# An RWKV-6 layer with its MLP on eight cores: one addition given to a DMA, and three reorderings of z, squares, residual and an MLP pair

## The chip, the cores and the metric

The kernel runs on 8 cores of one Trainium2 chip, each with its own two batch rows and nothing shared between cores. The time is device microseconds of the slowest core, and the number that is predicted is the median over several executions.

## The reference

The input x has shape 16 x 512 x 256; a core has 2 x 512 tokens of 256 channels.

```
xn  = layernorm(x)
out = x + attn(xn) + ffn(xn)

attn: xs = xn shifted by one token;  xx = xs - xn
      m  = tanh((xn + xx*maa_x) @ w1), five ranks of 32
      x_f = xn + xx*(maa_f + m_f @ w2_f)            f = w, k, v, r, g
      r, k, v = x_r @ W_r, x_k @ W_k, x_v @ W_v;    g = silu(x_g @ W_g)
      d = exp(-exp(decay + tanh(x_w @ dw1) @ dw2))
      per head of 16:  y_t = r_t (S + u k_t v_t);   S = S*d_t + k_t v_t
      return (groupnorm(y)*gamma + beta) * g @ W_o
ffn:  h = layernorm(xn)*gamma + beta                (h is called z in the kernel)
      return xn + 0.5*(silu(h @ fc1 + b1) @ fc2 + b2)
```

## The kernel before

A core works through four units of 256 tokens. While unit s is in its recurrence and MLP (the state stage), unit n = s + 1 goes through its mixing and projections, and unit q = s - 1 gets its norm, gate and output. Every engine (PE, DVE, ACT, POOL, SP) has one instruction list written out by hand, in the order in which it runs; semaphores tie the lists. PSUM is a ring of seven banks, and `tiles()` lists which result takes the next bank: a result that takes a bank waits until the one seven places earlier has been read out (`bank_free`). So `tiles()` decides what waits for whom.

What the change touches, by the names in the code:

- **Mixing**, `scale_mix(n, f)` (L1213) multiplies `mixed[f]` by xx on DVE. Then xn is added, for some inputs by DVE (`add_early`, L1218), for the others by an accumulating DMA that POOL issues (`add_xn`, L444). `mixed_up` is the matching wait of the readers. The buffers are `mixed0` for W, `mixed1` K, `mixed2` V, `mixed3` R, `mixed4` G. W's reader is `decay_rank` on PE (L527, L528); behind it stands `rises` (L610), the products of keys and values.
- **Rises**: ACT reads the odd half of PE's rises (`odd_rises`, L951), DVE adds the even half (`even_rises`, L1317), and DVE scans over them (`scan`, L1326). `times_r` (L1336) multiplies states by r, four times in a unit, and `sum_y` (L638) sums each on PE.
- **Inside a block of eight tokens**: `scores` (L569) on PE, then `inside_first` on DVE (L1270 to L1282), which reads the three score banks: sc0, then sc1 by L1274, then sc2 by L1277.
- **Mixes**: `mixes(n)` (L514) on PE fills four banks, and ACT reads them out in `mix` (L879).
- **MLP**: `z_turn` (L490) transposes z on PE, ACT reads it out as hT and hT_hi (`z`, L865, four instructions), DVE takes their difference (`split_z`, L1158), and `mlp_in(u, f)` (L474) makes a pair of 128-wide MLP columns out of hT_hi and hT_lo, read out by ACT's `mlp_silu` (L994).
- **Output**: `add_out` (L1196) and `residual` (L1182; L1189 for unit 0) on DVE; `squares` (L965) on ACT for the group variance. `vx` (L935) are ACT's four masked copies of the values, which the rises read.

Of the kernel before, what the change touches and what calls it, by code (L numbers as in the profile page):

```python
# [32 lines left out]
W_, K_, V_, R_, G_ = range(MIX)  # L33
# [19 lines left out]
MIXES = ["mv", "mw", "mk", "mr"]  # L53
FCS = [f"fc{f}" for f in range(0, FT, 2)]
# [7 lines left out]
def tiles():  # L62

    def of(u, *names):
        return [(name, u) for name in names]

    last = UNITS - 1
    order = of(0, "xn", "w1", *MIXES, "v") + of(1, "xn") + of(0, "td", "mg", "dw", "k", "r")
    order += of(1, "w1") + of(0, "g") + of(1, *MIXES) + of(2, "xn") + of(0, *SCORES, "kt", "vt", "z")
    order += of(1, "v", "td") + of(0, *RISES) + of(1, "k", "mg", "dw", "r")  # L70
    order += of(0, FCS[0]) + of(1, "g") + of(0, *FCS[1:3]) + of(2, "w1") + of(0, FCS[3]) + of(1, "z") + of(0, EARLY[0]) + of(1, *SCORES) + of(1, "kt", "vt")
    for s in range(1, last):
        n, q = s + 1, s - 1
        if s > 1:
            order += of(s, "kt", "vt")
        order += of(n, *MIXES) + of(s, FCS[0], *RISES, FCS[1]) + of(q, "var") + of(s, FCS[2])
        if n < last:
            order += of(n + 1, "xn")
        order += of(s, FCS[3])
        if q == 0:  # L80
            order += of(q, EARLY[1])
        order += of(n, "v", "td", "k") + of(q, "rstd") + of(n, "mg", "dw", "r") + of(q, *OUTS) + of(n, "g", "z")
        if n < last:
            order += of(n + 1, "w1")
        order += of(n, *SCORES)
    s, q = last, last - 1
    order += of(s, "kt", "vt", FCS[0]) + of(q, "var") + of(s, *RISES, *FCS[1:]) + of(q, "rstd")
    return order + of(q, *OUTS) + of(s, "var", "rstd")
# [23 lines left out]
def time_mix_and_mlp(nc, x, vectors, time_maa_w1, time_maa_w2, decay_w1, decay_w2, w_proj, w_o,  # L112
                     fc1_q, fc1_s, fc2_q, fc2_s, fc2_b, out):
    ctx = ExitStack()
    with ctx:
# [215 lines left out]
        def mixed_up(eng, n, f):  # L331

            if f == G_ and n < 2:
                eng.wait_ge(g_mixed, n + 1)
            elif f == G_:
                eng.wait_ge(mix_added[f], (n - 1) * 16)
            elif n == 0 or n == 1 and f in (V_, W_):
                eng.wait_ge(mix_ready, n * (COUNT - 1) + order(f))
            else:
                eng.wait_ge(mix_added[f], (n - (f in (V_, W_))) * 16)  # L340

        block = ctx.enter_context(nc.Block())

# [55 lines left out]
        @block.gpsimd  # L399
        def _(pool):  # L400
            tt = nc.gpsimd.tensor_tensor


            nc.gpsimd.memset(ident[:], 0.0).then_inc(built, 1)
            pool.wait_ge(built, 1)
            nc.gpsimd.affine_select(out=ident[:], in_=ident[:], compare_op=ALU.not_equal, fill=1.0, base=0,
                                    pattern=[[-1, P]], channel_multiplier=1).then_inc(ident_ready, 1)
            nc.gpsimd.memset(minus_half[:], -0.5)
            nc.gpsimd.memset(minus_one[:], -1.0)
            nc.gpsimd.memset(one[:], 1.0)  # L410
            nc.gpsimd.memset(eps_sb[:], EPS)
            nc.gpsimd.memset(xnT[:, :, 0:1], 0.0)
            nc.gpsimd.memset(gather[:, :, :], 0.0)
            nc.gpsimd.memset(grow[:, :, 0:1], 0.0).then_inc(consts_ready, 1)
            pool.wait_ge(consts_ready, 1)

            linked = [0]

            def link(ins):

                linked[0] += 1
                ins.then_inc(norm_step, 1)
                pool.wait_ge(norm_step, linked[0])

            def layer_norms(part):

                pool.wait_ge(moments_ready, part + 1)
                t = X_PARTS[part]
                mean, var, v = x_mom[:, t, 0], x_mom[:, t, 1], ln[:, :, t]
                tt(v[:, LN_NEG], mean, minus_one[:, t], ALU.mult)  # L430
                link(tt(v[:, LN_TMP], var, eps_sb[:, t], ALU.add))
                link(tt(v[:, LN_S1], v[:, LN_TMP], minus_half[:, t], ALU.pow))
                tt(v[:, LN_B1], v[:, LN_NEG], v[:, LN_S1], ALU.mult).then_inc(ln_ready, 1)
                link(tt(v[:, LN_TMP], v[:, LN_S1], var, ALU.mult))
                link(tt(v[:, LN_TMP2], v[:, LN_TMP], v[:, LN_S1], ALU.mult))
                link(tt(v[:, LN_TMP], v[:, LN_TMP2], eps_sb[:, t], ALU.add))
                link(tt(v[:, LN_TMP2], v[:, LN_TMP], minus_half[:, t], ALU.pow))
                link(tt(v[:, LN_S2], v[:, LN_TMP2], v[:, LN_S1], ALU.mult))
                tt(v[:, LN_SR], v[:, LN_S1], one[:, t], ALU.add)
                tt(v[:, LN_B2], v[:, LN_NEG], v[:, LN_S2], ALU.mult).then_inc(ln2_ready, 1)  # L440

            def add_xn(n, f):
                pool.wait_ge(mix_scaled, n * COUNT + order(f))
                nc.gpsimd.dma_start(mixed[f][:, :, :], xnT[:, :, tok(n, 1)], accum_op=ALU.add).then_inc(mix_added[f], 16)  # L444

            layer_norms(0)
            layer_norms(1)
            pool.wait_ge(ident_ready, 1)
            spread_perm = perm[:, :].rearrange("p (a h x i l) -> p x l a h i", a=CT, h=HT, x=2, i=2, l=2)
            packed_perm = ident[:, :].rearrange("p (a i x l h) -> p x l a h i", a=CT, h=HT, x=2, i=2, l=2)  # L450
            for x in range(2):
                for lo in range(2):
                    nc.gpsimd.tensor_copy(spread_perm[:, x, lo], packed_perm[:, x, lo])
            pool.wait_ge(heads_summed, 1)
            nc.gpsimd.tensor_copy(head_ones[:, :].rearrange("p (i h) -> p i h", h=HT),
                                  same_head[:].unsqueeze(1).to_broadcast([P, J8, HT]))
            for i in range(STRIPES):
                last = nc.gpsimd.tensor_copy(gather[:, i, i * HT:(i + 1) * HT], same_head[:])
            last.then_inc(gathers_ready, 1)
            layer_norms(2)  # L460
            for f in MIX_ORDER[2:-1]:
                add_xn(1, f)
            for n in range(2, UNITS):
                for f in MIX_ORDER:
                    add_xn(n, f)

        @block.tensor
        def _(pe):
# [290 lines left out]
            keys_by_token(1)  # L759
            values_by_token(1)  # L760
            sum_y(0, 2)
            sum_y(0, GROUPS - 1)
            for s in range(1, UNITS - 1):
                n, q = s + 1, s - 1
                if s > 1:
                    keys_by_token(s)
                    values_by_token(s)
                mixes(n)
                mlp_in(s, 0)
                rises(s)  # L770
                mlp_in(s, 2)
                group_var(q)
                mlp_in(s, 4)
                if n + 1 < UNITS:
                    xn_turn(n + 1)
                mlp_in(s, 6)
                if q == 0:
                    early_mlp(1)
                project(n, V_, "v")
                decay_rank(n)  # L780
                sum_y(s, 0)
                project(n, K_, "k")
                group_rstd(q)
                decay_out(n)
                sum_y(s, 1)
                project(n, R_, "r")
                sum_y(s, 2)
                output(q, 0)
                sum_y(s, 3)
                output(q, 1)  # L790
                project(n, G_, "g")
                z_turn(n)
                if n + 1 < UNITS:
                    rank(n + 1)
                scores(n)
# [26 lines left out]
        def _(act):  # L822
# [239 lines left out]
            for s in range(1, UNITS - 1):  # L1062
                n, q = s + 1, s - 1
                keys_by_token(s)
                values_by_token(s)
                for f in MIX_ORDER[:-1]:
                    mix(n, f)
                if s == 1:
                    squares(q)
                mlp_silu(s, 0)  # L1070
                odd_rises(s)
                grows(s)
                mlp_silu(s, 2)
# [16 lines left out]
                second_norm(n)  # L1090
                residual(q)
                gates(n)
                squares(s)
                z(n)
                if n + 1 < UNITS:
                    rank(n + 1)
            u = UNITS - 1
# [17 lines left out]
        def _(dve):  # L1115
# [315 lines left out]
            levels(0)  # L1431
            scale_mix(1, V_)
            add_early(1, V_)
            scale_mix(1, W_)
            add_early(1, W_)
            for f in MIX_ORDER[2:-1]:
                scale_mix(1, f)
            inside_first(0)
            split_fc1()
# [10 lines left out]
            inside_last(0)  # L1450
            levels(1)
            times_r(0, 2)
            times_r(0, GROUPS - 1)
            split_z(1)
            carry_over(1)
            for s in range(1, UNITS - 1):
                n, q = s + 1, s - 1
# [18 lines left out]
                levels(n)  # L1476
                y_out(s)
                add_out(q)
                split_z(n)
                residual(q)  # L1480
            u = UNITS - 1
            q = u - 1
            inside_first(u)
# [67 lines left out]
```

## Time and profile before

| | |
|---|---|
| median of 3 runs | 186.9 us (186.69 to 187.31) |
| the profiled execution | 185.75 us |
| its span on the slowest core, core 0 | 183.9 us |
| spans of the other cores | 181.7 to 182.8 us |
| mean granted TensorE clock | 0.972 on core 0, 0.981 on core 6, 0.991 on the others |
| busy share of the span (core 0) | PE 90%, DVE 83%, ACT 62%, POOL 19% |

The span runs from a core's first to its last instruction; the profiled execution's own time is 1.85 us longer. All times below are us from the start of core 0's span, unless another core is named. A busy share is a mean over stages with different limits, so the places where units meet are read one by one.

### The profile page before, as it was taken

How to read it: one execution, taken by the hardware profiler on the slowest of the kernel's cores; microseconds unless marked ns; L12 is line 12 of the kernel's file. 1: busy time of each engine (PE TensorE's matmuls, PEld its weight loads, DVE VectorE, ACT ScalarE, POOL GpSimd, SP SyncE). 2: the span in 40 equal slices, each digit the busy share in tenths (PEclk: the TensorE clock that was granted, in tenths of full speed). 3: DMA queues.
4: the chain of work that ended last, by engine and by line, in shares of the span. 5: the costliest groups of instructions: out<-in, count | busy, mean ns of one | idle time of the engine just before them, and what ended most of it. 6: DMA issues, size and time to landing. Idle time of an engine off the chain costs nothing.

```text
span 183.9 us, 4036 instructions; the slowest of 8 cores (181.7 to 183.9 us)
## 1 busy us (share of the span) xinstructions
PE 165.3 (90%) x1602; PEld 126.6 (69%) x1602; DVE 153.5 (83%) x263; ACT 114.8 (62%) x233; POOL 34.3 (19%) x67
## 2 busy tenths in 40 slices
PE   7669896979898967999999859999999979999993
PEld 6446682657877635997667548966778779966782
DVE  3399999999999999999989596999991299995542
ACT  3329689989975564987484857888810868930100
POOL 2649693230000000640020006400200000000000
PEclk9999999999999999999999966999999996999999
DMA  5899991080000000391030013910040010000011
GB/s 102 242 261 276 280 346 56 4 114 7 0 0 0 0 4 0 46 160 29 0 57 6 2 57 46 161 28 0 0 61 0 0 61 0 4 0 0 5 57 57
DMA packets 9523, 11.62 MB, mean 63 GB/s; under 512 B 960, under 2 KB 8992, under 8 KB 9248
## 3 DMA queue, kind: packets, MB, share of 16 engines
q1 hardware_dynamic: 6240, 8.21, 15.2%
q0 software_dynamic: 3264, 3.15, 12.0%
q8 instruction: 13, 0.21, 0.5%
q14 instruction: 6, 0.05, 0.1%
HBM read 7.16 MB, written 1.05 MB: 45 GB/s over the span
## 4 chain that ended last, share of the span: by engine, by line
PE 55%; DVE 15%; issue 3%; ACT 2%; DVEq 0%; ACTq 0%
PE ring L474 19%; PE ring L669 14%; PE y_ps L638 6%; DVE z_buf L1336 5%; PE ring L677 4%; PE ring L610 3%; PE ring L514 2%; PE ring L651 1%; DVE start L1326 1%; DVE fc_sb L1173 1%; PE ring L569 1%; PE ring L540 1%; PE ring L527 1%; ACT vx L935 1%; PE ring L490 1%
## 5 line engine op out<-in xcount | busy, mean ns | idle before, releaser
L1336 DVE TENSOR_TENSOR z_buf<-start,rk 128x2048 f32<-128x2048 f32 x16 | 35.9, 2286 | 0.1
L444 POOL DMA_DIRECT2D mixed<-xnT x12 | 14.9, 1763 | 88.8 <-DVE mixed L1213 88.8
L669 PE MATMUL ring<-fc_sb,y 128*128 128x256 f32 x128 | 29.7, 383 | 0.6 <-ACT y L994 0.6
L669 PEld LDWEIGHTS ring<-fc_sb,y 128*128 128x128 f32 x128 | 23.6, 190 | 5.3 <-issue 1.2
L879 ACT ACTIVATE mixed<-ring,vec 128x256 f32<-128x256 f32 x40 | 15.6, 490 | 8.2 <-PE ring L514 7.0
L474 PE MATMUL ring<-hT_hi,fc_hi 128*128 128x256 f32 x64 | 20.6, 322 | 0.0
L474 PE MATMUL ring<-hT_lo,fc_hi 128*128 128x256 f32 x64 | 19.1, 298 | 0.0
L474 PE MATMUL ring<-hT_hi,fc_lo 128*128 128x256 f32 x64 | 19.0, 297 | 0.0
L638 PE MATMUL y_ps<-z_buf,gather 128*32 128x256 f32 x256 | 16.9, 385 | 1.4 <-DVE z_buf L1336 1.4
L994 ACT ACTIVATE y<-ring,vec 128x256 f32<-128x256 f32 x32 | 13.5, 486 | 5.6 <-PE ring L474 5.5
L474 PEld LDWEIGHTS ring<-hT_hi,fc_hi 128*128 128x128 f32 x64 | 13.1, 205 | 2.7 <-issue 2.2
L1213 DVE TENSOR_TENSOR mixed<-mixed,xx 128x512 f32<-128x512 f32 x20 | 13.2, 687 | 0.6 <-ACT mixed L879 0.6
L474 PEld LDWEIGHTS ring<-hT_lo,fc_hi 128*128 128x128 f32 x64 | 13.2, 207 | 0.1
L474 PEld LDWEIGHTS ring<-hT_hi,fc_lo 128*128 128x128 f32 x64 | 13.1, 205 | 0.0
L638 PEld LDWEIGHTS y_ps<-z_buf,gather 128*32 128x32 f32 x256 | 6.8, 109 | 9.1 <-DVE z_buf L1336 3.2
L935 ACT ACTIVATE vx<-ring,here 128x512 f32<-128x512 f32 x16 | 9.8, 708 | 0.9 <-PE ring L593 0.9
L569 PE MATMUL ring<-e,head_ones 128*64 128x256 f32 (+2 forms) x64 | 9.0, 414 | 1.5 <-DVE e L1250 1.5
L1317 DVE SCALAR_TENSOR_TENSOR start<-ring,parity,start 128x128 f32<-128x128 f32 x32 | 8.6, 342 | 1.8 <-ACT start L951 1.8
L610 PE MATMUL ring<-vx,kt_sb 32*32 32x128 f32 x512 | 8.3, 304 | 1.8 <-ACT y L994 1.0
L514 PE MATMUL ring<-m_sb,w_sb 32*128 32x256 f32 x64 | 5.5, 466 | 4.4 <-DVE p L1274 3.9
L1326 DVE TENSOR_TENSOR_SCAN start<-grow,start 128x1056 f32<-128x1056 f32 x4 | 9.3, 2326 | 0.2
L958 ACT ACTIVATE g_sb<-ring 128x512 f32<-128x512 f32 x4 | 2.4, 597 | 10.9 <-PE ring L474 10.9
(151 smaller groups left out, 362.0 us busy)
## 6 DMA issues: line engine op xcount, KB each, us to landing
mixed<-xnT POOLq DMA_DIRECT2D x12, 256.0 KB, 5.1
y<-fc_q SPq DMA_DIRECT2D x1, 1024.0 KB, 11.5
y<-fc_s SPq DMA_DIRECT2D x1, 1024.0 KB, 15.8
fc_sb<-fc_q SPq DMA_DIRECT2D x1, 1024.0 KB, 15.5
sc<-fc_s SPq DMA_DIRECT2D x1, 1024.0 KB, 13.9
out<-resid SPq DMA_DIRECT2D x3, 256.0 KB, 2.1
x_sb<-x SPq DMA_DIRECT2D x2, 256.0 KB, 3.7
x_sb<-x SPq DMA_DIRECT2D x1, 512.0 KB, 9.5
```

The costliest lines, as they stand in the source:

```text
L444: nc.gpsimd.dma_start(mixed[f][:, :, :], xnT[:, :, tok(n, 1)], accum_op=ALU.add).then_inc(mix_added[f], 16)
L474: last = nc.tensor.matmul(ring[0:rows, AT[name, u] % RING, part], w, m, start=start, stop=stop)
L569: last = nc.tensor.matmul(ring[rows, AT[name, n] % RING, at:at + width], head_ones[:], e[:, a], start=True, stop=True)
L610: last = nc.tensor.matmul(to, kt_sb[tokens, t, keys], vx[tokens, :, t, keys], start=True, stop=True)
L638: last = nc.tensor.matmul(y_ps[rows, g // 2], gather[:, k], z[:, i * 2 + lo, a], start=(k == 0), stop=(k == STRIPES - 1))
L669: last = nc.tensor.matmul(out, y1[q % 2][:, f, t * P:(t + 1) * P], fc2_sb[:, f], start=(f == 0), stop=(alone and f == FT - 1))
L879: last = activation(mixed[f][:, a], pair(TILE_OF[f], n)[:, a], ACT.Identity, bias=vec[:, k:k + 1])
L935: last = activation(vx[:, i].rearrange("p t c -> p (t c)"), bank("vt", u), ACT.Copy, scale=here[:, i:i + 1])
L994: last = activation(y1[u % 2][:, f + k], pair(f"fc{f}", u)[:, k], ACT.Silu, bias=vec[:, FC1B + f + k:FC1B + f + k + 1])
L1213: tt(m, m, xx[n % 2][:, :, :], ALU.mult).then_inc(mix_scaled, 1)
L1326: nc.vector.tensor_tensor_scan(s, grow[:, :, :].rearrange("p l i -> p (l i)"), s, 0.0, ALU.mult, ALU.add).then_inc(scan_done, 1)
L1336: tt(z_of(u, g)[:, :, :, :], start[:, g * lanes:(g + 1) * lanes, 0:BLOCKS].unsqueeze(3).to_broadcast([P, lanes, BLOCKS, STEP]), rk[u % 2][ ...
```

## The change

Four edits:

1. For unit 1, DVE no longer adds xn to the mixed W: `add_early(1, W_)` is gone and POOL issues `add_xn(1, W_)` ahead of K and R. Readers of W wait for the DMA.
2. Between units 0 and 1, DVE's `split_z(1)` moves between the last two `times_r`, and PE's `mlp_in(1, 0)` between the last two `sum_y` of unit 0, ahead of `mixes(2)`. Its bank comes ahead of the four mix banks in `tiles()`, and ACT's `mlp_silu(1, 0)` ahead of the mixes.
3. At the end of each loop pass (s = 1 and 2), ACT runs `z(n)` ahead of `squares(s)`.
4. There too, DVE runs `residual(q)` ahead of `split_z(n)`.

```
@@ tiles()
-        if s > 1:
-            order += of(s, "kt", "vt")
-        order += of(n, *MIXES) + of(s, FCS[0], *RISES, FCS[1]) + of(q, "var") + of(s, FCS[2])
+        if s == 1:
+            order += of(s, FCS[0]) + of(n, *MIXES)
+        else:
+            order += of(s, "kt", "vt") + of(n, *MIXES) + of(s, FCS[0])
+        order += of(s, *RISES, FCS[1]) + of(q, "var") + of(s, FCS[2])
@@ mixed_up()
-            elif n == 0 or n == 1 and f in (V_, W_):
+            elif n == 0 or n == 1 and f == V_:
...
-                eng.wait_ge(mix_added[f], (n - (f in (V_, W_))) * 16)
+                eng.wait_ge(mix_added[f], (n - (f == V_)) * 16)
@@ POOL
-            for f in MIX_ORDER[2:-1]:
+            for f in MIX_ORDER[1:-1]:
                 add_xn(1, f)
@@ PE
             sum_y(0, 2)
+            mlp_in(1, 0)
             sum_y(0, GROUPS - 1)
...
-                mlp_in(s, 0)
+                if s > 1:
+                    mlp_in(s, 0)
@@ ACT
+                if s == 1:
+                    mlp_silu(s, 0)
                 for f in MIX_ORDER[:-1]:
                     mix(n, f)
                 if s == 1:
                     squares(q)
-                mlp_silu(s, 0)
+                else:
+                    mlp_silu(s, 0)
...
                 gates(n)
+                z(n)
                 squares(s)
-                z(n)
@@ DVE
-            scale_mix(1, W_)
-            add_early(1, W_)
-            for f in MIX_ORDER[2:-1]:
+            for f in MIX_ORDER[1:-1]:
                 scale_mix(1, f)
...
             times_r(0, 2)
+            split_z(1)
             times_r(0, GROUPS - 1)
-            split_z(1)
...
                 add_out(q)
+                residual(q)
                 split_z(n)
-                residual(q)
```

DVE before, where units 1 and 2 meet (s = 1): the output additions of unit 0, z's split, the residual of unit 0, and the first reads of unit 2's scores.

```order
L1196 SCALAR_TENSOR_TENSOR resid0<-ring,resid0 128x256 x2
L1158 TENSOR_TENSOR hT_lo<-hT,hT_hi 128x512
L1182 TENSOR_TENSOR resid0<-resid0,b2_sb 128x512
L1189 TENSOR_TENSOR resid0<-resid0,early_sb 128x512
L1270 TENSOR_TENSOR y_sb0<-ring,v_sb0 128x512
L1271 TENSOR_TENSOR p1<-ring,v_sb0 128x256
L1274 TENSOR_TENSOR p2<-ring,v_sb0 128x512
```

DVE at the same place in the changed kernel (its lines are numbered a few higher).

```order
L1203 SCALAR_TENSOR_TENSOR resid0<-ring,resid0 128x256 x2
L1189 TENSOR_TENSOR resid0<-resid0,b2_sb 128x512
L1196 TENSOR_TENSOR resid0<-resid0,early_sb 128x512
L1165 TENSOR_TENSOR hT_lo<-hT,hT_hi 128x512
L1277 TENSOR_TENSOR y_sb0<-ring,v_sb0 128x512
L1278 TENSOR_TENSOR p1<-ring,v_sb0 128x256
L1281 TENSOR_TENSOR p2<-ring,v_sb0 128x512
```

The two residual additions stand ahead of the split, which waits for ACT; what follows the split is the same.

DVE before at unit 1's mixing: V scaled and added, W scaled and added, K and R scaled, then the first reads of unit 0's scores.

```order
L1213 TENSOR_TENSOR mixed2<-mixed2,xx1 128x512
L1218 TENSOR_TENSOR mixed2<-mixed2,xnT 128x512
L1213 TENSOR_TENSOR mixed0<-mixed0,xx1 128x512
L1218 TENSOR_TENSOR mixed0<-mixed0,xnT 128x512
L1213 TENSOR_TENSOR mixed1<-mixed1,xx1 128x512
L1213 TENSOR_TENSOR mixed3<-mixed3,xx1 128x512
L1270 TENSOR_TENSOR y_sb0<-ring,v_sb0 128x512
```

POOL's first DMAs in the changed kernel; before, the list began with the K row.

```order
L446 DMA mixed0<-xnT 128x2x256
L446 DMA mixed1<-xnT 128x2x256
L446 DMA mixed3<-xnT 128x2x256
L446 DMA mixed2<-xnT 128x2x256
L446 DMA mixed0<-xnT 128x2x256
```

Nothing else is added: the `mixed0` addition left DVE's list, and one `mixed0` row joined POOL's.

## Rows read from the trace of the kernel before

**Rows 1.** Spans and mean granted TensorE clock, two of the cores

```profile
core 0: 183.9 us, clock 0.972
core 4: 182.8 us, clock 0.991
```

**Rows 2.** Chain that ended last (start us, length us, what): one DVE piece

```profile
69.61 0.61 DVE p L1274
```

**Rows 3.** DVE in order of time (start us, busy us), units 0 and 1

```profile
33.41 0.68 DVE L1213 TENSOR_TENSOR mixed<-mixed,xx 128x512 f32<-128x512 f32 x1
34.13 0.69 DVE L1218 TENSOR_TENSOR mixed<-mixed,xnT 128x512 f32<-128x512 f32 x1
34.73 1.29 DVE L1213 TENSOR_TENSOR mixed<-mixed,xx 128x512 f32<-128x512 f32 x2
41.74 2.15 DVE L1317 SCALAR_TENSOR_TENSOR start<-ring,parity,start 128x128 f32<-128x128 f32 x8
```

**Rows 4.** POOL's DMAs that add xn: first issue, its landing, all twelve

```profile
35.74 1.40 POOL L444 DMA_DIRECT2D mixed<-xnT  x1 [6.43 <-DVE mixed L1213]
mixed<-xnT POOLq DMA_DIRECT2D x1, 256.0 KB, 4.1
DMA to landing us min/median/max: 3.8/5.1/7.5
```

**Rows 5.** PE and ACT in order of time, unit 0's rises

```profile
37.10 0.40 PE L527 MATMUL ring<-mixed,dw_sb 128*64 128x256 f32 x1 [0.33 <-DVE p L1271]
38.99 1.89 PE L610 MATMUL ring<-vx,kt_sb 32*32 32x128 f32 x128 [0.80 <-DVE p L1277]
...
40.76 1.64 ACT L951 ACTIVATE start<-ring,parity 128x256 f32<-128x256 f32 x4 [0.72 <-PE ring L610]
```

**Rows 6.** DVE, PE, ACT in order of time, between units 0 and 1

```profile
70.13 1.22 DVE L1277 TENSOR_TENSOR p<-ring,v_sb 128x1024 f32<-128x1024 f32 x1
...
70.36 1.15 PE L514 MATMUL ring<-m_sb,w_sb 32*128 32x256 f32 x16 [1.25 <-DVE p L1274]
73.21 1.89 PE L610 MATMUL ring<-vx,kt_sb 32*32 32x128 f32 x128
...
71.49 3.03 ACT L879 ACTIVATE mixed<-ring,vec 128x256 f32<-128x256 f32 x8 [3.50 <-PE ring L514]
```

**Rows 7.** DVE, ACT, PE of core 0 in order of time, between units 1 and 2

```profile
101.28 0.75 DVE L1196 SCALAR_TENSOR_TENSOR resid<-ring,resid 128x256 f32<-128x256 f32 x2
103.94 0.69 DVE L1158 TENSOR_TENSOR hT_lo<-hT,hT_hi 128x512 fp32r<-128x512 f32 x1 [1.91 <-ACT hT_hi L865]
105.88 0.68 DVE L1270 TENSOR_TENSOR y_sb<-ring,v_sb 128x512 f32<-128x512 f32 x1
...
101.46 0.63 ACT L965 ACTIVATE y_sq<-y_sb 128x512 f32<-128x512 f32 x1 [0.71 <-PE ring L474]
105.03 2.42 ACT L935 ACTIVATE vx<-ring,here 128x512 f32<-128x512 f32 x4 [0.30 <-PE ring L593]
...
107.64 2.09 PE L514 MATMUL ring<-m_sb,w_sb 32*128 32x256 f32 x16 [2.65 <-DVE p L1274]
112.52 2.36 PE L610 MATMUL ring<-vx,kt_sb 32*32 32x128 f32 x128
```

**Rows 8.** PE of core 1 in order of time, between units 1 and 2

```profile
108.46 1.15 PE L514 MATMUL ring<-m_sb,w_sb 32*128 32x256 f32 x16 [2.65 <-DVE p L1274]
...
111.31 1.89 PE L610 MATMUL ring<-vx,kt_sb 32*32 32x128 f32 x128
```

**Rows 9.** Core 0 by stretch: busy us of PE, PEld, DVE, ACT, POOL, then PEclk

```profile
107.60:109.00 1.40, 1.36 (x12) 1.31 (x16) 1.40 (x3) 0.00 (x0) 0.00 (x0) 0.50 0.07 23
```

**Rows 10.** DVE, ACT, PE in order of time, between units 2 and 3

```profile
148.67 1.22 DVE L1277 TENSOR_TENSOR p<-ring,v_sb 128x1024 f32<-128x1024 f32 x1
...
146.97 2.42 ACT L935 ACTIVATE vx<-ring,here 128x512 f32<-128x512 f32 x4 [0.29 <-PE ring L593]
...
150.17 2.20 PE L610 MATMUL ring<-vx,kt_sb 32*32 32x128 f32 x128 [1.00 <-ACT y L994]
```

## Prediction, made blind

> **What bounds the kernel now.** I read the spans of the cores first [rows 1]: the profile is core 0's, the slowest at 183.9 us, and the next one is core 4 at 182.8. Core 0 ran longer at the lower clock than the others (0.972 against 0.991), so part of its lead is clock and not work. The chain of waits comes second. It consists of long PE pieces inside a unit and of DVE where two units meet: one of its DVE pieces is the second read of the scores at 69.61, on which PE's mixes wait [rows 2]. So I read the three meeting places and the stretch at 33 to 44 us, engine by engine in order of time. At each I ask which engine ends the wait, and what ends it once that engine is faster.
>
> **Edit 1, xn added to W by DMA.** Gain on DVE: the addition at 34.13 goes, and the step from the W multiply at 33.41 to the K multiply at 34.73 shrinks from 1.32 us to the 0.6 that one multiply takes when two follow each other, so 0.7 us [rows 3]. The cost is a wait on PE. The W multiply ends at 34.1. POOL began its first DMA at 35.74, 0.35 after the K multiply ended at 35.4, and that DMA landed 4.1 us after its issue [rows 3, 4]. W's takes that first place: issue 34.45, landing at about 38.5. Its reader started at 37.10 [rows 5]; it now starts 1.4 us later, near 38.55. Queued behind it on PE are the rises. They started at 38.99, after waiting for DVE's third score read; with the reader's four pairs taking 1.0 us (38.99 less 0.80 of waiting less 37.10 is 1.09, with their tail) they start at 39.55 instead, 0.55 late. ACT follows: its first odd copy began at 40.76 [rows 5] and moves to 41.3, done 0.5 later at 41.8. DVE, which reached the even additions at 41.74 [rows 3] and would now reach them at 41.0, waits for ACT until 41.85. So DVE is 0.1 us later than before at the scan, not 0.7 earlier. Both bounds come from the landings of the twelve DMAs, 3.8 to 7.5 us [rows 4]: at 3.8 DVE is 0.2 early, at 7.5 it is 3.5 late. I take 4.1, because that is the only DMA of the twelve that is the first one issued by an idle POOL beside the same DVE work, and W's becomes just that. K and R are issued about as early as before or one issue (1.4 us) later and are read after 40.8, so they cost nothing; if they landed late, the K product behind the rises would wait.
>
> The Trainium skill, page "DMA: Bandwidth & Descriptors" (Anatomy of one DMA — SWDGE (gpsimd) path), fits a POOL-issued DMA as about 2.0 us plus its bytes over 436 GB/s. For 256 KB that is an estimate of 2.6 us. The trace disagrees: none of its twelve took under 3.8. By the page W would land at 37.1, in time for its reader.
>
> **Edit 2, the MLP pair between two state sums.** PE has a gap of 1.25 us here, which ends with the mixes at 70.36 [rows 6]. The pair that followed the mixes (73.21 less 70.36 less 1.15, so 1.7 us) now runs ahead of it. But it takes a bank ahead of the four mixes, and so the last mix bank is now the one that held sc2, not sc1. The mixes then wait for DVE's third score read (70.13, busy 1.22, ending at 71.35) where they waited for the second [rows 6]. With the 0.1 from edit 1 they start at 71.6, 1.2 later. The rises before came after mixes and pair, at 73.21. Now nothing stands between, but the rises' last bank is that of the first mix, which ACT must have read. ACT started its mixes 1.13 after PE and takes 0.75 for each of the four (3.03 for eight instructions) [rows 6]: 71.6 + 1.13 + 0.85 = 73.6. So the rises start at about 73.65, 0.45 late. With edit 1 at either of its ends this sum is 0.15 or 3.85 late. From here to the next meeting place PE runs without a wait that the chain shows, so a delay at the rises is a delay of everything. The split itself costs DVE nothing new: its 0.6 us stands ahead of the last multiply by r and not behind it. **Edits 1 and 2 together: 0.45 us lost.**
>
> **Edits 3 and 4 between units 1 and 2.** DVE finishes the output additions at 102.03 and then waits 1.91 us for ACT's last hT_hi; the split starts at 103.94, the two residual additions follow, and the score reads start at 105.88 [rows 7]. In the new order the residual additions (105.88 less the split's end at 104.55, 1.33 us) fill the wait and end at about 103.4. ACT no longer runs the squares first (101.46 to 101.99, and it waited 0.71 before them), so z is ready at 103.35 or earlier [rows 7]. The split runs 103.4 to 104.0, and the reads start at 104.0: 1.9 us earlier. Bounds: nothing, if z came as late as before with all else late too; 1.9, the whole wait. I take 1.9, since both halves of it are known rows. PE's mixes, which waited 2.65 us for the second read and started at 107.64 [rows 7], start at 105.75.
>
> The rises get less of it, as ACT becomes the bound. On a core at full clock they come 2.85 us after the mixes (108.46 to 111.31 on core 1) [rows 8]. They need two of ACT's mixes (the bank of their last is that of the second mix), and ACT is at its masked copies until 107.45 [rows 7], as before. The two mixes take it to 108.95. So the rises start at 109.0, where core 1's distance gives 107.64 + 2.85 = 110.5: **1.5 us gained at full clock**, 0.4 of the 1.9 being left in ACT's queue. The squares, moved behind z, are wanted only by the variance after the next MLP pair, and cost nothing.
>
> Core 0 has more to win. After the wait its granted clock stood at 0.50 [rows 9], the 1.2 GHz level; its mixes took 2.09 instead of 1.15 and its rises came at 112.52 instead of 110.5, with 0.5 more in the rises themselves [rows 7, 8]. Core 1 had the same 2.65 us of PE idle and kept its clock, so it is not settled by the idle alone; a shortened wait (0.8 us, from PE's end at 105.0) makes the drop less likely. That is worth 2.5 us on such a core.
>
> **Edits 3 and 4 between units 2 and 3.** Here no mixes follow; the rises wait. The third score read ran from 148.67 to 149.89, and the rises started at 150.17, 0.28 later, as they did after that read in unit 0 [rows 10, 5]. The profile names ACT's MLP read-out, but the rises don't wait for it in the code. With one residual addition (0.6) and the squares (0.5) out of the way, the third read ends at 148.8. Then ACT's masked copies are last, which end at 149.39 [rows 10] and don't move. The rises start at 149.55: **0.6 us gained**, not 1.1. From there on PE, ACT's odd copies and DVE's scan move together to the end.
>
> **The sum.** At full clock -0.45 + 1.5 + 0.6, a gain of 1.65 us: core 4 goes from 182.8 to 181.15. Core 0 gains 2.5 more and falls below that. So the slowest span falls from 183.9 by 1.65 to 2.75; I take 2.1, as another core may catch a drop of the clock. The profiled execution of 185.75 would go to about 183.65. The median of the runs stands 1.15 above that execution, and the same difference gives 186.9 - 2.1 = **184.8 us**.
>
> **Rivals.**
> - *W lands late (slower).* Each us of landing beyond 4.1 is one us for all that follows, since DVE runs from the scan to 70 us without a pause. At 6.2 us it has eaten the 2.1, from 6.8 on the kernel is slower, and at 7.5 it stands at 188.2. For it: 7.5 exists in the trace [rows 4]. Against it: that is the end of a queue of four, and W's is the first of three. 0.08.
> - *W lands in time.* Landing below 2.7 us: DVE keeps its 0.7, the rises between units 0 and 1 start at 72.9, 0.3 early, and the time is 184.8 - 0.8 = 184.0. Against it: the 3.8. This is what the page's rule above gives. 0.04.
> - *The early score reads are hidden.* ACT's queue (masked copies, then mixes) or the reads' own inputs could hold the rises between units 1 and 2 to their old time. Then only 0.6 - 0.45 = 0.15 is left: 186.75, no change. Against it: the copies' row ends 1.5 us ahead of the new start. 0.10.
> - *The clock falls elsewhere.* The new PE waits, 1.4 us before W's reader and 1.9 before the mixes between units 0 and 1, could cost cores the 2.0 to 2.5 us that core 0 lost: the gain would be spent, 186.5 to 187.3. At the second place PE's last sum ended at 70.36 - 1.25 = 69.1 and comes 0.6 later, behind the split, so 1.9 is left; against it: at 2.65 us of waiting core 1 kept its clock. 0.08.
>
> **How the numbers follow.** My forecast has 0.70 and gives 183.9 to 185.6 by the 1.65, the 2.75 and the landings from 3.8 to 4.5. The rest is 0.30 as listed. A measurement of this kernel tells about 0.3%, 0.56 us, from no change. Faster by more than that: the forecast and the early landing, 0.74. Within it: the hidden reads and most of the clock, 0.17. Slower: the late landing and a little of the clock, 0.09. A range of 183.6 to 186.9 leaves out the late landing (0.08), half of the clock (0.04), and 0.06 for drops of the clock on the slowest core that the new order avoids in every run.
>
> **What would show it.** W's DMA is issued near 34.4 and lands 3.8 to 4.3 later; PE waits for POOL's DMA ahead of its reader; even additions start near 41.85. The mixes between units 0 and 1 start near 71.6, after the third read, the rises near 73.65. Between units 1 and 2 DVE has no wait over 0.2 us between the output additions and the score reads, which start about 2.0 us after those end, and PE idles about 0.8 us, not 2.65, ahead of the mixes; the rises then wait for ACT's mixes. Between units 2 and 3 the rises follow the masked copies. Wrong would be: rises of unit 0 later than 40.2, a half clock after either new wait, or sums waiting for the multiplies by r in unit 2 or 3 because DVE, not PE, has become the bound there.

## The result and the profile after

The changed kernel took 183.91 and 184.62 us, the kernel before 186.9 us (median, 186.69 to 187.31). The ratio is 0.985, 95% interval 0.982 to 0.989: 2.7 us faster, against a forecast of 2.1 (184.8 us, range 183.6 to 186.9). Executions in which some cores ran at a clearly lower clock than the rest are left out of every ratio here: four of the changed kernel's six (199.19 to 200.08 us, two cores at a mean clock of 0.84 to 0.85), the profiled one among them, and one of six before (201.22 us), so of the profile I read the six other cores. The times given for the experiments are medians over all executions.

Spans and mean granted TensorE clock of the changed kernel, core 1 at the low clock and three of the six others:

```profile
core 1: 197.4 us, clock 0.848
core 2: 181.3 us, clock 0.981
...
core 5: 180.1 us, clock 0.991
core 6: 182.6 us, clock 0.972
```

Against [rows 1] the slowest span, of the six now, fell from 183.9 to 182.6, which is less than the 1.65 that the work alone should have given. Core 5 fell by 1.6 from the 181.7 of core 1 before; both have a clock of 0.991. So the work got faster by about what was forecast, and the clock took something back on the other cores. The four places show where.

**Unit 0's rises, core 2** (POOL, PE, ACT and DVE in order of time: start us, busy us, engine, line, operation, count, in brackets the idle time before and what ended it), and the landing of W's DMA:

```profile
34.43 3.89 POOL L446 DMA_DIRECT2D mixed<-xnT  x3 [5.11 <-DVE mixed L1220]
...
38.58 0.43 PE L529 MATMUL ring<-mixed,dw_sb 128*64 128x256 f32 x1 [1.79 <-DMA mixed<-xnT]
...
39.59 1.90 PE L612 MATMUL ring<-vx,kt_sb 32*32 32x128 f32 x128
...
41.39 1.64 ACT L955 ACTIVATE start<-ring,parity 128x256 f32<-128x256 f32 x4 [1.30 <-PE ring L612]
...
41.93 2.16 DVE L1324 SCALAR_TENSOR_TENSOR start<-ring,parity,start 128x128 f32<-128x128 f32 x8 [0.82 <-ACT start L955]
44.18 2.36 DVE L1333 TENSOR_TENSOR_SCAN start<-grow,start 128x1056 f32<-128x1056 f32 x1
```

```profile
mixed<-xnT POOLq DMA_DIRECT2D x1, 256.0 KB, 4.1
```

The DMA goes out at 34.43, lands 4.1 us later, and its reader starts at 38.58, behind 1.79 us of waiting for that DMA. In [rows 5] it started at 37.10 and waited for DVE. The delay runs on as forecast: rises at 39.59, ACT's odd copies at 41.39, and DVE, which has its 0.7 us in hand, loses 0.82 us of waiting for ACT ahead of the even additions.

On core 6 more was lost: a half clock followed the same wait for W's DMA. The rises took 2.59 us and the scan came 12.76 us after DVE's first multiply for unit 1, where core 5 has 12.10. By stretch on core 6 (length, then busy us of PE, PEld, DVE, ACT, POOL, then the granted clock, DMA share, GB/s):

```profile
40.00:42.00 2.00, 2.00 (x122) 1.79 (x128) 1.45 (x2) 0.43 (x2) 0.00 (x0) 0.59 0.97 141
```

**Between units 0 and 1, core 2** (PE, DVE, ACT):

```profile
68.86 1.07 PE L640 MATMUL y_ps<-z_buf,gather 128*32 128x256 f32 x16
71.83 1.36 PE L516 MATMUL ring<-m_sb,w_sb 32*128 32x256 f32 x16 [1.90 <-DVE p L1284]
74.12 2.81 PE L612 MATMUL ring<-vx,kt_sb 32*32 32x128 f32 x128 [0.93 <-ACT mixed L883]
...
70.47 1.21 DVE L1284 TENSOR_TENSOR p<-ring,v_sb 128x1024 f32<-128x1024 f32 x1
...
73.14 3.02 ACT L883 ACTIVATE mixed<-ring,vec 128x256 f32<-128x256 f32 x8 [3.52 <-PE ring L516]
```

The mixes now wait for the third score read (L1284) where they waited for the second in [rows 6], and the rises wait for ACT's first mix. PE's idle time ahead of the mixes grew from 1.25 to 1.90 us. Before, PE also idled 1.13 us ahead of its last state sum (core 0):

```profile
68.04 1.07 PE L638 MATMUL y_ps<-z_buf,gather 128*32 128x256 f32 x16 [1.13 <-DVE z_buf L1336]
```

Edit 2 filled that wait and lengthened the next, so PE's idle time in the two together fell from 2.38 to 1.90. The new thing is the clock behind it: the rises take 2.81 us and took 1.89. By stretch on core 2:

```profile
70.00:72.00 2.00, 0.17 (x4) 0.20 (x8) 2.00 (x4) 0.00 (x0) 0.00 (x0) 1.00 0.00 0
72.00:74.00 2.00, 1.19 (x16) 0.57 (x15) 2.00 (x6) 0.86 (x3) 0.00 (x0) 0.66 0.00 0
74.00:76.00 2.00, 1.88 (x101) 1.74 (x102) 1.97 (x5) 2.00 (x6) 0.41 (x1) 0.50 0.00 0
```

The same stretch on core 5, which had the same wait:

```profile
74.00:76.00 2.00, 1.14 (x94) 1.11 (x101) 1.97 (x5) 2.00 (x6) 0.00 (x0) 1.00 0.00 0
```

Core 2 sits at 0.50, the 1.2 GHz level, while core 5 stays at 1.00. From the mixes here to the mixes of the next meeting place core 2 needs 36.98 us (71.83 to 108.81) and core 5 34.77. The other four exceed core 5 too, by 2.3 (core 3), 2.3 (core 4), 2.5 (core 6) and 2.3 us (core 7). Five of six cores met a half clock here; before, two of eight did (cores 3 and 4, where the rises came 4.2 us after the mixes and not 2.85).

**Between units 1 and 2, core 2** (DVE, ACT, PE):

```profile
104.23 0.75 DVE L1203 SCALAR_TENSOR_TENSOR resid<-ring,resid 128x256 f32<-128x256 f32 x2
105.11 0.69 DVE L1189 TENSOR_TENSOR resid<-resid,b_sb 128x512 f32<-128x512 f32 x1
...
106.45 0.69 DVE L1165 TENSOR_TENSOR hT_lo<-hT,hT_hi 128x512 fp32r<-128x512 f32 x1
107.05 0.68 DVE L1277 TENSOR_TENSOR y_sb<-ring,v_sb 128x512 f32<-128x512 f32 x1
...
107.98 2.42 ACT L939 ACTIVATE vx<-ring,here 128x512 f32<-128x512 f32 x4 [0.29 <-PE ring L595]
110.27 3.04 ACT L883 ACTIVATE mixed<-ring,vec 128x256 f32<-128x256 f32 x8
...
108.81 1.15 PE L516 MATMUL ring<-m_sb,w_sb 32*128 32x256 f32 x16 [0.87 <-DVE p L1281]
...
112.00 1.89 PE L612 MATMUL ring<-vx,kt_sb 32*32 32x128 f32 x128 [0.40 <-ACT mixed L883]
```

DVE's 1.91 us of waiting in [rows 7] are gone: residual (L1189), split (L1165) and reads (L1277) follow each other with no idle time marked. PE idles 0.87 us ahead of the mixes where it idled 2.65, its clock holds (mixes 1.15 us, not the 2.09 of core 0), and the rises now wait for ACT, which goes from its masked copies straight into its mixes.

**Between units 2 and 3, core 2** (DVE, ACT, PE):

```profile
144.41 0.69 DVE L1165 TENSOR_TENSOR hT_lo<-hT,hT_hi 128x512 fp32r<-128x512 f32 x1 [2.96 <-ACT hT_hi L869]
...
145.97 2.42 ACT L939 ACTIVATE vx<-ring,here 128x512 f32<-128x512 f32 x4 [0.30 <-PE ring L595]
...
148.44 1.90 PE L612 MATMUL ring<-vx,kt_sb 32*32 32x128 f32 x128 [0.28 <-ACT vx L939]
```

The rises follow ACT's masked copies, as forecast, where in [rows 10] they came 0.28 us after the third score read.

For all that follows I measure stages between fixed starts, since cores and executions begin at different times. V is DVE's first multiply for unit 1's mixing (32.10 on core 2). Each number is the difference of two starts in us, on a core whose clock stayed full over these stages:

| stage | before, core 1 | changed, core 5 | gain |
|---|---|---|---|
| V to unit 0's scan | 11.90 | 12.10 | -0.20 |
| scan to mixes, units 0/1 | 26.38 | 27.63 | -1.25 |
| mixes to rises of unit 1 | 2.85 | 2.12 | +0.73 |
| rises to mixes, units 1/2 | 34.41 | 32.65 | +1.76 |
| mixes to rises of unit 2 | 2.85 | 3.18 | -0.33 |
| rises of unit 2 to those of unit 3 | 37.33 | 36.44 | +0.89 |
| to DVE's last end | 30.84 | 30.67 | +0.17 |
| sum | 146.56 | 144.79 | +1.77 |

### The profile page after: what moved, and what is told of

The parts are those of the page before. It is cut to its first block, busy times and chain, and to the rows that moved or that the text cites. A ratio compares the mean times of both kernels' runs of the same rounds, so it can differ in the third digit from the quotient of the medians.

```text
span 197.4 us, 4036 instructions; the slowest of 8 cores (180.1 to 197.4 us)
## 1 busy us (share of the span) xinstructions
PE 184.0 (93%) x1602; PEld 137.4 (70%) x1602; DVE 154.2 (78%) x262; ACT 114.9 (58%) x233; POOL 35.5 (18%) x68
## 3 DMA queue, kind: packets, MB, share of 16 engines
HBM read 7.16 MB, written 1.05 MB: 42 GB/s over the span
## 4 chain that ended last, share of the span: by engine, by line
PE 77%; DVE 10%; ACT 4%; DMA 4%; issue 3%; POOL 1%; DVEq 0%; ACTq 0%; POOLq 0%
PE ring L476 27%; PE ring L671 17%; PE y_ps L640 10%; PE ring L679 4%; PE ring L612 4%; PE ring L571 4%; DVE mixed L1220 2%; DMA mixed<-xnT 2%; PE ring L542 2%; PE ring L653 2%; PE ring L529 2%; DVE mixed L1225 2%; PE ring L595 2%; DMA x_sb<-x 2%; ACT mixed L883 1%
## 5 line engine op out<-in xcount | busy, mean ns | idle before, releaser
L671 PE MATMUL ring<-fc_sb,y 128*128 128x256 f32 x128 | 34.9, 433 | 0.5 <-ACT y L998 0.5
L446 POOL DMA_DIRECT2D mixed<-xnT x13 | 16.1, 1799 | 93.2 <-DVE mixed L1220 93.2
L671 PEld LDWEIGHTS ring<-fc_sb,y 128*128 128x128 f32 x128 | 27.0, 217 | 7.0 <-issue 1.5
L640 PE MATMUL y_ps<-z_buf,gather 128*32 128x256 f32 x256 | 20.0, 440 | 0.0
L476 PEld LDWEIGHTS ring<-hT_hi,fc_hi 128*128 128x128 f32 x64 | 14.0, 219 | 2.7 <-issue 2.1
L476 PEld LDWEIGHTS ring<-hT_lo,fc_hi 128*128 128x128 f32 x64 | 14.1, 221 | 0.1
L476 PEld LDWEIGHTS ring<-hT_hi,fc_lo 128*128 128x128 f32 x64 | 14.1, 220 | 0.0
L571 PE MATMUL ring<-e,head_ones 128*64 128x256 f32 (+2 forms) x64 | 10.6, 477 | 1.1 <-DVE e L1257 1.1
L1352 DVE TENSOR_TENSOR y_sb<-y_sb,y_ps 128x512 f32<-128x512 f32 (+1 forms) x5 | 2.8, 578 | 8.7 <-PE y_ps L640 8.7
L679 PE MATMUL ring<-wo_sb,y_sb 128*128 128x256 f32 x32 | 9.6, 433 | 0.0
```

What stands on the lines that cost most here:

```text
L476: last = nc.tensor.matmul(ring[0:rows, AT[name, u] % RING, part], w, m, start=start, stop=stop)
L571: last = nc.tensor.matmul(ring[rows, AT[name, n] % RING, at:at + width], head_ones[:], e[:, a], start=True, stop=True)
L640: last = nc.tensor.matmul(y_ps[rows, g // 2], gather[:, k], z[:, i * 2 + lo, a], start=(k == 0), stop=(k == STRIPES - 1))
L671: last = nc.tensor.matmul(out, y1[q % 2][:, f, t * P:(t + 1) * P], fc2_sb[:, f], start=(f == 0), stop=(alone and f == FT - 1))
L679: last = nc.tensor.matmul(out, y_sb[q % 2][:, c, t * P:(t + 1) * P], wo_sb[:, c], start=(alone and c == 0), stop=(c == CT - 1))
```

## Experiments

Theory A is the prediction's: edits 3 and 4 make the gain, and edits 1 and 2 cost 0.45 us at full clock. Theory B divides it the other way. When the first runs had settled this, two questions were left: whether W's landing is all that edit 1 loses, and whether PE's longer wait is what takes the clock. The runs came on three more chips. On each the kernel before ran between the others, and the ratios are against that. On these chips the mean granted clock was lower than on the first, for the kernel before as well (mostly 0.93 to 0.98; it took 188 to 190.5 us there). So small differences are read from the stages, on the cores with the fullest clock.

**Halving the change.** Edits 3 and 4 alone:

```
+                z(n)
                 squares(s)
-                z(n)
...
+                residual(q)
                 split_z(n)
-                residual(q)
```

> Edits 3 and 4 alone (z ahead of squares, residual ahead of the split); xn is added to W by DVE and the MLP pair stands behind the mixes, as before. Theory A (these two edits make the gain, edits 1 and 2 cost 0.2 to 0.9 us at the rises between units 0 and 1): rises there at their old place, 1.5 us gained between units 1 and 2, 0.6 between units 2 and 3, so 2.1 us or more, 1.1 to 1.6% under the kernel before and under the changed kernel too by 0.5 to 2 us, since PE's second wait of 1.9 us and the half clock behind it go. Theory B (DVE's relief and the filled PE gap of edits 1 and 2 make most of the gain): at most 0.5% under the kernel before, and over the changed kernel.

It took 187.5 us against 190.47, ratio 0.988 (0.979 to 0.996). PE on its core 1, between units 0 and 1 and between 1 and 2:

```profile
70.42 1.15 PE L514 MATMUL ring<-m_sb,w_sb 32*128 32x256 f32 x16 [1.25 <-DVE p L1274]
...
73.27 1.89 PE L610 MATMUL ring<-vx,kt_sb 32*32 32x128 f32 x128
...
105.92 1.15 PE L514 MATMUL ring<-m_sb,w_sb 32*128 32x256 f32 x16 [0.88 <-DVE p L1274]
...
109.11 1.89 PE L610 MATMUL ring<-vx,kt_sb 32*32 32x128 f32 x128 [0.38 <-ACT mixed L879]
```

The first place stands as in [rows 6] (1.25 us of waiting, rises 2.85 after the mixes); at the second the wait is 0.88 and the rises wait for ACT, as in the changed kernel. Its stages from the rises of unit 1 on are the changed kernel's to 0.01 us (32.65, 3.19, 36.45, 30.66). These are edits 3 and 4, and they are the whole gain.

The other half, edits 1 and 2 without 3 and 4:

> Edits 1 and 2 alone (xn to W by DMA, the MLP pair between the sums). Theory A: unit 0's rises 0.6 us late behind the DMA, the scan 0.2 late, the rises between units 0 and 1 0.9 late, with a half clock behind PE's 1.9 us of waiting on several cores for 1 to 1.5 us more: 0.3 to 1.2% slower than before. Theory B: 0.3% or more faster.

It took 191.7 us (190.11 to 201.1, seven executions) against 190.47, which scatters too widely for a ratio; the stages decide. PE on its core 0, between units 1 and 2:

```profile
110.91 1.15 PE L516 MATMUL ring<-m_sb,w_sb 32*128 32x256 f32 x16 [2.64 <-DVE p L1281]
```

The old 2.64 us of waiting are back. On its core 7, whose clock was at 1.00 around both meeting places, the stages ahead of it are the changed kernel's (12.09, 27.63, 2.12 against the 11.90, 26.38, 2.85 of before): 0.7 us lost by the rises of unit 1, and 2.85 again from the mixes to the rises of unit 2. B falls.

Then one of the first two edits each. The change without edit 2, the MLP pair (edits 1, 3, 4):

```
-        if s == 1:
-            order += of(s, FCS[0]) + of(n, *MIXES)
...
             sum_y(0, 2)
-            mlp_in(1, 0)
             sum_y(0, GROUPS - 1)
```

> Edits 1, 3 and 4; the MLP pair stands behind the mixes as before. Theory A: the scan of unit 0 is 0.2 us late, the mixes between units 0 and 1 wait for the second score read again and their rises come 0.2 late instead of 0.9; 1.9 us or more under the kernel before, so 0.99 or below, and 0.5 to 1.5 us under the changed kernel. Theory B: slower than the changed kernel, by the 1.7 us pair that no longer fills a gap.

It took 186.6 us, ratio 0.983 (0.979 to 0.988). And the change without edit 1, W's DMA (edits 2, 3, 4; the cut shows the part on POOL):

```
-            for f in MIX_ORDER[1:-1]:
+            for f in MIX_ORDER[2:-1]:
                 add_xn(1, f)
```

> Edits 2, 3 and 4; DVE adds xn to W as before. Theory A: unit 0's rises and scan at their old places; the mixes between units 0 and 1 wait for the third score read and start 1.1 us later than before, the rises 0.7 later, with the half clock behind the wait where a core meets it: like the changed kernel or 0.2 us under it. Theory B (DVE's 0.7 us is kept in the changed kernel): 0.7 us over the changed kernel.

It took 189.22 us, ratio 0.999 (0.993 to 1.005). Both carry edits 3 and 4, and their intervals do not touch: the kernel with the pair has lost the gain. At full clock the stages up to the rises of unit 1 differ by little: 12.09 + 26.38 + 2.85 = 41.32 us without the pair and 11.90 + 27.65 + 2.13 = 41.68 without the DMA, against 41.13 before and 41.85 with both. So edit 1 costs 0.19 and edit 2 about 0.53. The 0.36 us between the two are not the 1.6% (3 us) between their ratios. The traces show the rest in the clock: with the pair the rises of unit 1 took 2.58 to 2.81 us on six of eight cores, without it 1.89 or 1.90 on all. From there to the next mixes cores 0 to 3 needed 34.0 to 35.2 us with the pair and 32.65 without it, where two of the four had lost 1.4 us ahead of the rises.

**The clock behind PE's wait.** Is it PE's wait that brings the half clock? Two kernels on one chip, the changed kernel again, and the same with four matmuls of no use in the wait (they write a bank that the mixes overwrite):

```
             sum_y(0, GROUPS - 1)
+            bank_free(pe, AT["mv", 2])
+            keep_clock(bank("mv", 2)[:, half(0)], 4)
```

> The changed kernel again, on the chip of the next three. Theory A: about 1.5% under the kernel before where cores keep their clock elsewhere; a half clock behind PE's 1.9 us of waiting between units 0 and 1 on most cores, with 2.2 us lost on each. Theory B has no other number here.

> The changed kernel with four more matmuls of 256 columns, 1.7 us of PE, whose product is overwritten, in PE's wait ahead of the mixes between units 0 and 1. Theory A (the 1.9 us of waiting brings the half clock, which costs 2.2 us): the clock stays at 2.4 GHz there, rises to the next mixes take 32.65 us on all cores in place of 34 to 35, and the kernel is 1 to 2 us under the changed kernel. Rival (the half clock there is the chip's or the load's, whatever PE does in the gap): the drop stays at the same place on as many cores and the time does not change.

The changed kernel took 187.08 us against 188.15, ratio 0.994 (0.990 to 0.998); with the four matmuls 184.77, ratio 0.981 (0.976 to 0.985). The intervals do not touch. Core 0 of the changed kernel, by stretch:

```profile
74.00:76.00 2.00, 2.00 (x116) 1.77 (x115) 1.97 (x5) 2.00 (x7) 0.55 (x1) 0.50 0.04 8
```

Core 0 with the matmuls in the wait, by stretch, and its PE in order of time (L718 are the added ones; each shows as two records):

```profile
74.00:76.00 2.00, 1.69 (x128) 1.58 (x128) 1.97 (x5) 2.00 (x7) 0.05 (x1) 1.00 0.04 8
```

```profile
70.22 1.99 PE L718 MATMUL ring<-early_sb 128*128 128x256 f32 x8
72.19 1.15 PE L516 MATMUL ring<-m_sb,w_sb 32*128 32x256 f32 x16
74.31 1.89 PE L612 MATMUL ring<-vx,kt_sb 32*32 32x128 f32 x128 [0.97 <-ACT mixed L885]
```

The mixes come no earlier and no later (27.64 us after the scan in both); only the wait is filled. The clock then stays at 1.00 and the rises take 1.89 us. From the rises to the next mixes cores 0 to 3 need 33.7 us each, where the changed kernel needed 35.2 to 36.1 (cores 4 to 7: 34.4 to 34.5, against 34.3 to 36.9). The expectation had 32.65 on all cores and missed; the remaining 1.05 on core 0 come with a later dip (granted clock 0.91 at 80 to 90 us), which w_first on the same chip shows too (0.90, and 33.75 us). So the half clock here is the wait's doing: taking away the idle time, and not the delay, takes it away. The Trainium skill, page "TensorE: Matmul & The Clock Gate" (Part 1: The HAM clock gate), says that a block on the chip sets the clock by how busy TensorE has been of late; these runs agree with it, by the 0.50 and the 1.00 above.

**W's landing.** The changed kernel issues W's DMA behind the multiply for W, which stands behind those for V. This kernel (edits 1, 3 and 4) multiplies W first, so that its DMA goes out earlier:

```
+            scale_mix(1, W_)
             scale_mix(1, V_)
             add_early(1, V_)
-            for f in MIX_ORDER[1:-1]:
+            for f in MIX_ORDER[2:-1]:
                 scale_mix(1, f)
...
             def add_xn(n, f):
-                pool.wait_ge(mix_scaled, n * COUNT + order(f))
+                pool.wait_ge(mix_scaled, n * COUNT + (1 if n == 1 and f == W_ else order(f)))
```

> Edits 1, 3 and 4, with unit 1's W multiplied ahead of its V, so that W's DMA is issued 1.3 us earlier; the MLP pair stands behind the mixes. Theory A (W's landing is all that takes back DVE's 0.7 us): W lands at about its reader's old place, the reader starts 5.0 to 5.2 us after DVE's first multiply of unit 1 as before, unit 0's rises 6.2 to 6.4 after it in place of 7.5 and its scan 11.2 in place of 12.1 (before: 11.9); 0.7 us under the version with z and residual alone, 1.7% or more under the kernel before. Rival (PE or ACT bound this stretch whatever W does): the scan at 11.9 or later.

It took 184.63 us against 188.15, ratio 0.980 (0.974 to 0.986). Core 0, DVE and PE in order of time:

```profile
32.75 1.29 DVE L1213 TENSOR_TENSOR mixed<-mixed,xx 128x512 f32<-128x512 f32 x2
...
41.68 2.15 DVE L1317 SCALAR_TENSOR_TENSOR start<-ring,parity,start 128x128 f32<-128x128 f32 x8
43.92 2.36 DVE L1326 TENSOR_TENSOR_SCAN start<-grow,start 128x1056 f32<-128x1056 f32 x1
...
37.75 0.43 PE L527 MATMUL ring<-mixed,dw_sb 128*64 128x256 f32 x1
...
38.84 1.89 PE L610 MATMUL ring<-vx,kt_sb 32*32 32x128 f32 x128
```

W's reader comes 5.00 us behind the first multiply (6.48 with the DMA behind V's), with no wait marked ahead of it, and the scan at 43.92 - 32.75 = 11.17, where before had 11.90. DVE's 0.7 us were there to be had, and the landing alone had eaten them. On its cores 1, 2, 3 and 6 a half clock followed the mixes between units 0 and 1 all the same (rises 4.15 to 4.89 us after them instead of 2.85), although PE waits 1.25 us there as in the kernel before.

**One edit of the last two.** Edit 4 alone, the residual's additions ahead of the split:

> Edit 4 alone: residual ahead of the split, squares ahead of z as before. Theory A (ACT's masked copies and the mixes behind them hold the rises once DVE is 1.3 us earlier): nearly the whole gain without edit 3; between units 1 and 2 the rises 1.4 us earlier, between units 2 and 3 0.6 to 0.7, 2.0 to 2.4 us at full clock and 1% under the kernel before. Rival (the two edits add up): the rises 1.0 and 0.1 us earlier, half of the gain of both.

It took 185.62 us against 188.15, ratio 0.986 (0.980 to 0.992). Core 0, DVE and PE:

```profile
104.94 0.69 DVE L1158 TENSOR_TENSOR hT_lo<-hT,hT_hi 128x512 fp32r<-128x512 f32 x1 [0.36 <-ACT hT_hi L865]
...
107.31 1.15 PE L514 MATMUL ring<-m_sb,w_sb 32*128 32x256 f32 x16 [1.33 <-DVE p L1274]
```

Edit 3 alone, z ahead of the squares:

> Edit 3 alone: z ahead of squares, residual behind the split. Theory A: the split and the score reads 0.5 us earlier at both places and the rises with them, 1.0 to 1.2 us at full clock, 0.5% or more under the kernel before; with edit 4 alone it adds up to more than both together, since ACT's copies hold the rises at the end of either. Rival (without the residual's place nothing comes earlier): no change.

It took 186.22 us (184.6 to 188.98) against 190.48, with no interval. Core 0, ACT, DVE and PE:

```profile
100.95 0.60 ACT L958 ACTIVATE g_sb<-ring 128x512 f32<-128x512 f32 x1 [1.99 <-PE ring L474]
101.44 0.56 ACT L865 ACTIVATE hT<-ring,vec 128x256 f32<-128x256 f32 x1
...
103.41 0.69 DVE L1158 TENSOR_TENSOR hT_lo<-hT,hT_hi 128x512 fp32r<-128x512 f32 x1 [0.58 <-ACT hT_hi L865]
...
107.10 1.15 PE L514 MATMUL ring<-m_sb,w_sb 32*128 32x256 f32 x16 [1.31 <-DVE p L1274]
```

Here the expectation missed: I had the mixes 0.5 us earlier, by the time that the squares take, and they came about 1.3 earlier (PE waits 1.31 us, not 2.65). I had left out that ACT also idled 0.71 us ahead of the squares [rows 7], and z behind them. The row names PE, but the squares need y, to which DVE adds the state sums, and on core 0 before this addition ended at 101.36, 0.10 ahead of them; now z follows the gates at once. So either edit alone halves PE's wait (1.33, 1.31), and the two together bring it to 0.87. At the rises of unit 2 the difference is smaller still: with either edit alone they come 2.85 us behind the mixes, right behind the MLP pair and some 1.3 us earlier than before; with both ACT's mixes are last, and they come 1.43 earlier. Between units 2 and 3 they give 0.6 (edit 4) and 0.5 (edit 3), and 0.9 together.

**Both mends together.** w_first with two matmuls of no use behind each of the two state sums, run beside w_first again:

```
             sum_y(0, 2)
+            bank_free(pe, AT["mw", 2])
+            keep_clock(bank("mv", 2)[:, half(0)], 2)
             sum_y(0, GROUPS - 1)
+            keep_clock(bank("mv", 2)[:, half(0)], 2)
```

> The version with W multiplied first (edits 1, 3, 4), and four more matmuls in PE's two waits between units 0 and 1, two in each, whose product is overwritten. Theory A: scan of unit 0 at 11.2 us after DVE's first multiply of unit 1; no half clock between the last state sums of unit 0 and the rises, where half of the cores met it in the version without; 0 to 1.5 us under that version, 1.8 to 2.6% under the kernel before. Rival: as without the matmuls.

> The version with W multiplied first once more, beside the one with the added matmuls: 1.7 to 2.2% under the kernel before by theory A.

It took 183.92 us against 190.48, ratio 0.972 (0.967 to 0.977); w_first took 185.43, ratio 0.972 (0.969 to 0.975), more than the 1.7 to 2.2% expected. Core 0 of the first, PE:

```profile
66.10 1.13 PE L716 MATMUL ring<-early_sb 128*128 128x256 f32 x4
...
68.30 1.13 PE L716 MATMUL ring<-early_sb 128*128 128x256 f32 x4
69.62 1.15 PE L514 MATMUL ring<-m_sb,w_sb 32*128 32x256 f32 x16 [0.19 <-DVE p L1277]
```

The wait is 0.19 us and no core shows a half clock there (rises 2.84 to 2.85 behind the mixes on all eight), where w_first had it on cores 0, 4 and 5 (4.24 to 4.25). By time the two can't be told apart, so what the matmuls are worth here is shown by the stages alone: 1.4 us on each core that met the half clock. Both beat the kernel before by 2.8%.

## Why the prediction was right in the sum, and where it was wrong

**Edit 1: mechanism right, 0.1 us off at full clock.** Forecast: W's DMA issued at 34.45, landing 4.1 us later, reader 38.55, rises 39.55, even additions 41.85. Measured on core 2: 34.43, 4.1, 38.58, 39.59, 41.93. The choice of the one first DMA of an idle POOL as the price, out of 3.8 to 7.5 [rows 4], carried this. The loss at the scan is 0.20 against 0.1. A half clock after the wait for the DMA, which the prediction had named as a sign of being wrong, came on one of the six cores, and with it 0.86 instead of 0.20. On four cores of another chip the granted clock was 0.81 at 38 to 40 us with and without edit 1, and there the edit moved the scan from 11.90 (z_resid) to 12.4 to 12.5 us after V (no_pair): DVE's 0.7 us in hand had covered such delays. The Trainium skill's page "DMA: Bandwidth & Descriptors" (Anatomy of one DMA — SWDGE (gpsimd) path) gives an estimate of 2.6 us for this DMA; the measured 4.1 disagrees, and the "W lands in time" rival falls with it. w_first shows what that rival would have been worth: 0.7 us at the scan.

**Edit 2: mechanism right, size off.** The mixes wait for the third read and the rises for ACT's first mix, as forecast. The mixes came at 71.83 and not at 71.6: of the 0.23, 0.1 is edit 1's, and DVE came to the third read 0.14 later after the scan than before (26.29 against 26.15 us). Edits 1 and 2 together cost 41.85 - 41.13 = 0.72 us and not 0.45.

**Edits 3 and 4, units 1 and 2: right.** Forecast: PE idle 0.8 us ahead of the mixes, rises bound by ACT's copies and mixes, 1.5 us gained at full clock. Measured: 0.87, bound by ACT, and 1.76 - 0.33 = 1.43. The drop of the clock that followed this wait on cores 0, 5 and 6 before is gone.

**Edits 3 and 4, units 2 and 3: bound right, size off.** ACT's copies are last, as said, but the gain is 0.89 and not 0.6. About 0.7 of it arises at these rises. The other 0.2 lies ahead of them: the first state sum of unit 2 begins 0.31 us behind the last product of W's reader in z_resid (core 1) and began 0.51 behind it before, which the prediction had not priced. The forecast had also nothing for the 0.17 us behind the last rises.

**The clock: wrong.** This is the step that failed. I gave "the clock falls elsewhere" 0.08, on the ground that core 1 had kept its clock through 2.65 us of waiting. One core that escapes says little about eight: cores 0, 5 and 6 had lost it at that same wait, and cores 3 and 4 behind the 1.25 us between units 0 and 1, while the prediction drew on cores 0 and 1. In the changed kernel five of the six cores lost it behind the 1.90 us between units 0 and 1, at 2.2 to 2.5 us each, and on the second chip seven of eight. The price of 2.5 us was read from core 0 as well: by the stages core 0 had lost 2.35 us there, and cores 5 and 6 only 1.15. keep_warm prices it in time: 0.994 against 0.981, some 2.4 us of 188. So the 0.45 of extra gain that I took for cores escaping the old drop (2.1 instead of 1.65) was no gain of the clock: the drop moved to an earlier place and to more cores.

**The sum.** The work gives 1.77 at full clock where I had 1.65, since 0.27 more lost by edits 1 and 2 and 0.07 less between units 1 and 2 stand against 0.29 and 0.17 more gained behind them. The slowest span of the six fell by only 1.3 us (183.9 to 182.6); in the two executions that were compared it was 182.8 and 182.1. The time fell by 2.7 against the median of before, but by 1.1 and 1.8 against its profiled execution (185.75 to 184.62 and 183.91), which was its fastest. The forecast had carried over to the changed kernel the 1.15 us by which the median of before stands above that execution. The two new ones show nothing of it, and no trace says where it was spent before. So the sum of the mechanisms was right at full clock, the clock term was wrong in sign on most cores, and that the number came out near in spite of it is in part luck. Without the half clock the same edits give 1.9% on the second chip, and with it 0.6%.

What stays open: whether edit 1 alone is worth keeping. By the stages the kernel without edits 1 and 2 is 0.2 us better at full clock than the one with edit 1, but the two intervals (0.979 to 0.996, 0.979 to 0.988) overlap. It also stays open why some cores keep their clock through a wait at which others lose it, and why 1.90 us in one wait cost more cores the clock than 1.13 and 1.25 us in two.

## What to carry to other kernels

A wait on TensorE cost its length here and, on many cores, 1.2 to 2.5 us of half clock behind it, so a change that lengthens one wait by 0.65 us is to be priced on all cores of the trace, not on the one that escaped. If the wait can't be removed, a few matmuls into a bank that is overwritten anyway can hold the clock, as they did on all eight cores here. When an addition is moved from VectorE to a DMA, the DMA's flight sets the place in the order at which its input has to be made: the product whose DMA is read first is multiplied first.

## What the runs showed of the hardware that was not expected

- A half clock (0.50) followed a TensorE idle time of 1.90 us on five of six cores (seven of eight on a second chip), and of 1.25 us on two to four of eight, while 2.65 us left it at 1.00 on five of eight. Four matmuls in the 1.90 us kept it at 1.00 on all eight.
- A 256 KB DMA issued by an idle POOL, adding into a tile, landed 4.1 us after its issue in both kernels, whether for W or for K.
